# A decoder layer with 4-bit weights: attention head steps moved between ScalarE and VectorE, one instruction block from the heads to the end

## The chip, the cores and the metric

One Trainium2 chip; the program runs on its 8 cores, each of which computes 128 of the 1024 query rows. The metric is the device time in microseconds (us) of the slowest core, as a median over runs. TensorE (PE) multiplies matrices, VectorE (DVE), ScalarE (ACT) and GpSimd (POOL) work elementwise, SyncE (SP) issues the DMA transfers.

## The reference

Three sublayers, each with a residual and a layer norm: causal self-attention with rotary embedding (16 heads of 64, 512 keys), a quantised product with a context matrix, and a feed-forward with 4-bit weights and low-rank additions.

```python
x = _layernorm(x + attn(x, Wq, Wk, Wv, Wo))        # softmax((q k^T) / 8, causal) v, then @ Wo
x = _layernorm(x + matmul(fake_quant(x), fake_quant(ctx)))
  # fake_quant(a) = (clip(round(a / s + z), 0, 255) - z) * s
x = _layernorm(x + y3)
  # W = NF4[codes] * absmax, blocks of 64;  DM = 1024, DFF = 2752, low rank 16
  # y1 = x @ Wg + x @ ga @ gb;  y2 = x @ Wu + x @ ua @ ub;  x3 = relu(y1) * y2
  # y3 = x3 @ Wd + x3 @ da @ db
```

## The kernel before, in words

**The tiles.** The 4-bit weights come as 66 code tiles of 128x1024. Every core turns all of them into floats, and this work (the dequantisation) runs beside everything else from the first microsecond. A tile takes two *stages* (STAGES = 2). ScalarE applies four leaky slopes to it (`term`, line 203, all recorded at line 191), VectorE clamps it, adds the first term and adds the second (`step`: lines 227, 241, 250), GpSimd clamps another copy (258) and multiplies by the block scales (270). Buffers are double, so ScalarE's term for a tile waits for VectorE's step of the tile before, and GpSimd's product for line 250. Tiles 0 to 19 are weights of the down product; they are written to DRAM (`spill`) and come back late. Tiles 20 to 63 are gate and up weights, in the order in which TensorE uses them, and tiles 64 and 65 are the last of the down product. The ring holds 20 tiles, so 40 tiles are ready when the feed-forward begins; tile 40 can be written only when the first gate tile has been used (`weight_used`).

**The order is written out by hand.** Each engine has its own instruction queue, and the stages are placed in it between the other steps: `A_TILES` = 24 tiles lie beside the q, k, v projection (0 to 152 us), `B_TILES` = 10 beside the heads (152 to 247 us), `O_TILES` = 4 beside the output projection (247 to 269 us), `X_TILES` = 2 beside the cross stage (269 to 297 us), the last 26 beside the feed-forward.

**Heads** (`attention_phase`, 20 turns). In turn i, TensorE computes the scores of head i and adds the mask (693, 696), transposes the probabilities of head i-2 (702) and multiplies those of head i-3 with v (711). VectorE takes the maximum (827), scales and negates it (829), inverts the sum of head i-1 (834) and normalises the probabilities of head i-1 (836); each second turn it also copies a finished pair of heads out of PSUM (824) and rounds a context tile (806). ScalarE computes exp (771) and copies the transposed probabilities of head i-2 out of PSUM (777). GpSimd scales a context tile (659) and centres it into bf16 (665). Each turn carries one dequantisation stage.

**Output projection** (719). Eight slices of Wo, in 3 slots (`WO`); SyncE loads slice i when product i-3 is done (627), in pairs behind the code tiles that it feeds.

**Cross stage.** After the first norm (ln1) the input is quantised and transposed, then 756 multiplies it with the context. Beside that GpSimd builds `base`, the column term plus the residual (681), and adds the row term to it (684). VectorE then adds the product to it (883), and runs the second norm (ln2), whose last step is line 528. Stage 78 of the dequantisation stands before line 883, stage 79 behind the norm.

**Feed-forward** (`ffn_phase`, a new block: at its start all engines wait for one another). TensorE transposes the normed input (1035), ScalarE copies it out (1095). Then for each of six chunks, `gate_up(c, 0)` and `gate_up(c, 1)` (1005) of 8 products, each with its low-rank product (1011), relu on ScalarE (1084), the product of the halves on VectorE (`hidden`, 1117), a transposition (1018), and a copy (1090). Chunks 0 to 4 are 512 wide, chunk 5 is 256 wide and has one PSUM bank for both halves, so `gate_up(5, 1)` waits for `relu(5)`. Down products (1029) fill in from chunk 3 on, and most follow at the end. The lists `gate_ready`, `ready` and `turned` say behind which stage of the dequantisation (counted from stage 80) ScalarE does relu, VectorE `hidden`, and ScalarE the copy, of each chunk:

```python
gate_ready = [9, 13, 21, 29, 40, 51]
ready = [10, 17, 25, 34, 45, 52]
turned = [14, 22, 30, 39, 50, 52]
```

## Time and profile before

| | us |
|---|---|
| median of 3 runs (lowest to highest) | 469.04 (468.14 to 469.41) |
| the profiled execution | 468.2 |
| its span, core 6, the slowest | 466.3 |
| spans of cores 0 to 7 | 462.7, 456.8, 456.4, 464.4, 456.6, 463.1, 466.3, 458.3 |
| busy: PE, DVE, ACT, POOL | 372.9, 317.4, 313.4, 291.7 |

The span runs from the first to the last instruction of a core; 1.9 us of the execution lie outside it. No engine is busy all the time, and the bound changes from stage to stage, so the windows (busy time by stretch) and the timelines of each stage say more than the shares of the span. In the rows a bracket such as [2.21 <-DVE oT L824] is the idle time before the instruction and what ended it. Two matrix instructions stand for one float product, since each is run in two passes.

### The profile page before, as it was taken

Reading aid. Unit: us, or ns where it says so; the run is one execution under the profiler, and the core shown is the slowest. Engines: PE = TensorE matmul, PEld = TensorE weight load, DVE = VectorE, ACT = ScalarE, POOL = GpSimd, SP = SyncE. Lnnn points to the kernel's source line nnn. Section 1 sums busy time; section 2 is a strip of 40 time slices with the busy share of each in tenths; the row PEclk is TensorE's granted clock in tenths of the full one; section 3 lists DMA queues with packets and bytes.
Section 4 is the critical chain, followed back from the end, with each engine's and each line's share of the span. In section 5 each row is a group of like instructions: output and inputs, shape, how many; then the busy total and the mean of one; then the engine's idle time right before and its main releaser. Section 6 shows DMA issues by size and latency. Waiting matters only on the chain. (4 is left out here: it accounts for less than half of the span.)

```text
span 466.3 us, 4344 instructions; the slowest of 8 cores (456.4 to 466.3 us)
## 1 busy us (share of the span) xinstructions
PE 372.9 (80%) x1222; PEld 206.9 (44%) x1222; DVE 317.4 (68%) x374; ACT 313.4 (67%) x343; POOL 291.7 (63%) x161
## 2 busy tenths in 40 slices
PE   2999799699998987586757633498999998759993
PEld 1447345588786244253432211253444442434641
DVE  0276999994565689999979576387587877850003
ACT  0559777865898776566688642599899999850000
POOL 1256666866487398888786727378788798870000
PEclk9999899799999557978879866598999999779997
DMA  8999876899984698445244900475666342336601
GB/s 206 334 334 313 270 224 225 211 327 337 330 272 170 179 303 299 153 147 163 71 151 127 330 17 0 90 253 190 222 229 207 109 146 74 118 136 206 244 1 45
DMA packets 28600, 90.51 MB, mean 194 GB/s; under 512 B 4160, under 2 KB 5568, under 8 KB 28512
## 3 DMA queue, kind: packets, MB, share of 16 engines
q1 hardware_dynamic: 28576, 90.23, 61.0%
q8 instruction: 10, 0.16, 0.1%
q14 instruction: 14, 0.11, 0.1%
HBM read 76.58 MB, written 11.01 MB: 188 GB/s over the span
## 5 line engine op out<-in xcount | busy, mean ns | idle before, releaser
L270 POOL TENSOR_TENSOR ring<-ring,scale_rows 128x1024 f32<-128x1024 f32 x66 | 170.0, 2576 | 85.6 <-DVE ring L250 84.4
L250 DVE TENSOR_TENSOR ring<-term_b,sum 128x1024 f32<-128x1024 f32 x66 | 80.7, 1222 | 37.6 <-ACT term_b L191 33.3
L1005 PE MATMUL gu<-ring,x2T 128*128 128x512 f32 (+1 forms) x192 | 86.6, 608 | 13.4 <-ACT h L1084 7.1
L191 ACT ACTIVATE bent<-code,slope_bias 128x1024 f32<-128x1024 int32 x66 | 75.4, 1142 | 32.1 <-DMA code<-in_codes 26.3
L241 DVE SCALAR_TENSOR_TENSOR sum<-term_a,sum 128x1024 f32<-128x1024 f32 x66 | 80.4, 1218 | 23.9 <-ACT term_a L191 20.3
L258 POOL TENSOR_SCALAR sum<-code 128x1024 f32<-128x1024 int32 x66 | 75.3, 1141 | 21.4 <-DMA code<-in_codes 15.9
L227 DVE TENSOR_SCALAR clamp_a<-code 128x1024 f32<-128x1024 int32 x66 | 66.6, 1009 | 25.3 <-DMA code<-in_codes 22.5
L191 ACT ACTIVATE term_a<-bent,slope_bias 128x1024 f32<-128x1024 f32 x66 | 73.0, 1106 | 12.4 <-DVE sum L241 12.4
L191 ACT ACTIVATE bent<-bent,slope_bias 128x1024 f32<-128x1024 f32 x66 | 75.2, 1140 | 0.0
L191 ACT ACTIVATE term_b<-clamp_a,slope_bias 128x1024 f32<-128x1024 f32 x66 | 72.9, 1105 | 0.0
L429 PE MATMUL qkv_acc<-x_all,w_qkv_slots 128*128 128x512 f32 x128 | 59.2, 625 | 12.6 <-DMA x_all<-in_xT 9.1
L1005 PEld LDWEIGHTS gu<-ring,x2T 128*128 128x128 f32 x192 | 39.7, 213 | 57.7 <-issue 40.4
L424 PE MATMUL qkv_acc<-w_qkv_slots,x_all 128*128 128x256 f32 x256 | 58.0, 390 | 5.4 <-DVE v L460 4.5
L424 PEld LDWEIGHTS qkv_acc<-w_qkv_slots,x_all 128*128 128x128 f32 x256 | 50.0, 196 | 13.2 <-DVE v L460 4.7
L429 PEld LDWEIGHTS qkv_acc<-x_all,w_qkv_slots 128*128 128x128 f32 x128 | 25.5, 201 | 44.8 <-issue 41.0
L711 PE MATMUL out_ps<-probT,v 128*64 128x128 f32 x128 | 23.8, 347 | 13.2 <-DVE oT L824 13.2
L665 POOL TENSOR_SCALAR ctx_q<-ctx_raw 128x1024 bf16<-128x1024 f32 x8 | 29.5, 3682 | 0.7
L693 PE MATMUL o_acc<-ring,qT 64*128 64x512 f32 x32 | 25.1, 876 | 3.2 <-PEq L301 3.2
L711 PEld LDWEIGHTS out_ps<-probT,v 128*64 128x64 f32 x128 | 19.2, 180 | 17.4 <-issue 17.4
L1126 DVE TENSOR_TENSOR h<-x,y_first 128x512 f32<-128x512 f32 x1 | 0.7, 686 | 36.1 <-PE y_first L1075 36.1
L719 PE MATMUL o_acc<-wo_slots,oT 128*128 128x512 f32 x32 | 16.4, 661 | 6.6 <-DMA wo_slots<-in_w_o 5.7
L536 ACT ACTIVATE ln_rstd<-ln_rstd 128x1 f32<-128x1 f32 x3 | 0.6, 203 | 29.7 <-DVE ln_rstd L518 29.7
(112 smaller groups left out, 354.4 us busy)
## 6 DMA issues: line engine op xcount, KB each, us to landing
code<-in_codes SPq DMA_DIRECT2D x66, 512.0 KB, 7.2
w_qkv_slots<-in_w_qkv SPq DMA_DIRECT2D x24, 512.0 KB, 11.6
spill<-ring SPq DMA_DIRECT2D x20, 512.0 KB, 11.1
late<-spill SPq DMA_DIRECT2D x20, 512.0 KB, 5.0
ctx_raw<-in_ctx SPq DMA_DIRECT2D x8, 512.0 KB, 4.6
wo_slots<-in_w_o SPq DMA_DIRECT2D x8, 512.0 KB, 8.5
scale_rows<-in_scales SPq DMA_DIRECT2D x10, 256.0 KB, 4.2
x_all<-in_xT SPq DMA_DIRECT2D x4, 512.0 KB, 10.7
```

What stands on the lines that cost most here:

```text
L191: self.nc.scalar.activation(out, src, ACT.Prelu, bias=self.bias[:, j:j + 1], scale=scale, alpha=alpha).then_inc(done, 1)
L227: self.nc.vector.tensor_scalar(self.clamp_a[:, p % BUFS], self.code[:, p % CODES], CLAMP_A[1], CLAMP_A[0], ALU.min, ALU.max).then_inc(self ...
L241: self.nc.vector.scalar_tensor_tensor(out=total, in0=self.term_a[:], scalar=OFFSET, in1=total, op0=ALU.add, op1=ALU.add).then_inc(self.a_a ...
L250: self.nc.vector.tensor_tensor(self.ring[:, slot_of(p)], self.term_b[:], total, ALU.add).then_inc(self.b_added, 1)
L258: self.nc.gpsimd.tensor_scalar(self.sum[:, slot], src, CLAMP_B[1], CLAMP_B[0], ALU.min, ALU.max).then_inc(self.clamp_b_ready, 1)
L270: self.nc.gpsimd.tensor_tensor(slot, slot, rows, ALU.mult).then_inc(self.weight_ready, 1)
L424: last = nc.tensor.matmul(to, x_all[:, kt, t * P:(t + 1) * P], rows, start=begin and t % 2 == 0, stop=end and t % 2 == 1)
L429: last = nc.tensor.matmul(acc[:, BANKS[n][e]], cols, x_all[:, kt], start=begin, stop=end)
L665: nc.gpsimd.tensor_scalar(ctx_q[:, i], t, ROUND + 255.0, -(ROUND + QMID), ALU.min, ALU.add).then_inc(ctx_done, 1)
L693: nc.tensor.matmul(score[:, h % 2], qT[rows, h // 2], kT[rows, h // 2], start=True, stop=False)
L711: last = nc.tensor.matmul(out_ps[rows], v[:, j, h * HD:(h + 1) * HD], probT[:, h % 2, j], start=j == 0, stop=j == ST - 1)
L1005: last = nc.tensor.matmul(to, x2T[:, kt], tile[:, k * wide:(k + 1) * wide], start=kt == 0, stop=False)
```

## The change

Softmax's factor 1/8 is put into the rotary table of q, so VectorE's maximum is only negated, in the same instruction. ScalarE normalises the probabilities (`Copy` with a per-row scale) where it copied the transposed ones, and VectorE copies those out of PSUM. VectorE centres the context tiles right behind rounding them. ScalarE adds the row term to `base` in GpSimd's place. `Wo` gets a fourth slot (the storage of q), and its loads stand ahead of the code tiles in SyncE's queue, one each. Stage 78 moves behind the second norm on VectorE. The feed-forward shares the block of the attention: TensorE waits for the normed input, SyncE for the end of the cross product. In chunks 1 to 4 both low-rank products stand together, between the halves. Relu, `hidden` and the copies get other places, and the copy of the transposed input stands behind stage 82 in place of stage 80.

```diff
-WO = 3
+WO = 4
...
-        wo = sb("wo_slots", [P, WO, D])
+        wo_own = sb("wo_slots", [P, WO - 1, D])
+        wo = [wo_own[:, i] for i in range(WO - 1)] + [qT[:].rearrange("p c n -> p (c n)")]
...
             sp.wait_ge(turned_done, HEADS)
             sp.dma_start(x1[:], x).then_inc(x_landed, 16)
-            for i in range(O_TILES + X_TILES):
+            load_wo(WO - 1)
+            for i in range(O_TILES):
+                load_wo(WO + i)
...
+                deq.feed(sp, p + i)
 
         @block.gpsimd
         def _(pool):
                 pool.wait_ge(ctx_landed[i % 2], 16 * (i // 2 + 1))
                 t = ctx_raw[:, i % 2]
                 nc.gpsimd.tensor_scalar(t, t, qc[:, 5:6], qc[:, 3:4], ALU.mult, ALU.add).then_inc(ctx_scaled, 1)
-
-            def center_ctx(i):
-
-                pool.wait_ge(ctx_rounded, i + 1)
-                t = ctx_raw[:, i % 2]
...
                 deq.on_gpsimd(pool, A_TILES + i, A_TILES + i + 1)
-                if i < KT:
-                    center_ctx(i)
                 if i + 1 < KT:
                     scale_ctx(i + 1)
             p = A_TILES + B_TILES
             pool.wait_ge(x_ready, 1)
             pool.wait_ge(col_ready, 2)
             nc.gpsimd.tensor_tensor(base, col_term, x1[:], ALU.add).then_inc(base_step, 1)
...
                 last.then_inc(o_done, 1)
 
                 if i < HEADS:
                     act.wait_ge(neg_done, i + 1)
                     wait(act, turned_done, i - 2)
...
             nc.scalar.activation(sunk, q1[:], ACT.Copy, accum_out=q_sum).then_inc(q_summed, 1)
-            for stage in range(WO_END + 2, EARLY * STAGES):
+            deq.term(act, WO_END + 2)
+            act.wait_ge(row_ready, 1)
+            act.wait_ge(base_step, 1)
+            nc.scalar.activation(base, base, ACT.Identity, bias=row_term).then_inc(base_step, 1)
+            for stage in range(WO_END + 3, EARLY * STAGES):
                 deq.term(act, stage)
             ln2.root(act)
 
...
                 nc.vector.tensor_scalar(t, t, ROUND, ROUND, ALU.add, ALU.max).then_inc(ctx_rounded, 1)
+                dve.wait_ge(ctx_rounded, i + 1)
+                nc.vector.tensor_scalar(ctx_q[:, i], t, ROUND + 255.0, -(ROUND + QMID), ALU.min, ALU.add
+                                        ).then_inc(ctx_done, 1)
 
             def column_term(n):
                 dve.wait_ge(col_done, n + 1)
                     nc.vector.tensor_copy(oT[:, p], out_ps).then_inc(out_copied, 1)
...
-                    nc.vector.tensor_reduce(row_max[:, i:i + 1], score[:, i % 2], AX_X, ALU.max).then_inc(max_done, 1)
-                    dve.wait_ge(max_done, i + 1)
-                    nc.vector.tensor_scalar(row_max[:, i:i + 1], row_max[:, i:i + 1], -scale, None, ALU.mult
+                    nc.vector.tensor_reduce(row_max[:, i:i + 1], score[:, i % 2], AX_X, ALU.max, negate=True
                                             ).then_inc(neg_done, 1)
                 h = i - 1
...
-                    dve.wait_ge(inv_done, h + 1)
-                    nc.vector.tensor_scalar(prob(h), prob(h), row_sum[:, h:h + 1], None, ALU.mult
-                                            ).then_inc(norm_done, 1)
+                h = i - TRANSPOSE
+                if 0 <= h < HEADS:
+                    dve.wait_ge(turned_done, h + 1)
+                    wait(dve, pv_done, h - 1)
+                    nc.vector.tensor_copy(probT[:, h % 2], turned[:]).then_inc(turned_copied, 1)
                 if i % 2 == 1 and i // 2 < KT:
                     round_ctx(i // 2)
                 if i == HEADS:
             dve.wait_ge(q_summed, 1)
             dve.wait_ge(qc_step, 5)
             nc.vector.tensor_scalar(row_term, q_sum, mid_sum, qc[:, 9:10], ALU.add, ALU.mult).then_inc(row_ready, 1)
-            for stage in range(WO_END + 1, EARLY * STAGES - 1):
-                deq.step(dve, stage)
+            deq.step(dve, WO_END + 1)
             dve.wait_ge(base_step, 2)
             for n in range(2):
                 dve.wait_ge(acc_done, n + 1)
                                                op0=ALU.mult, op1=ALU.add).then_inc(y_added, 1)
                 dve.wait_ge(y_added, n + 1)
                 last = ln2.half(x1, n)
-            ln2.finish(dve, x1[:], x1[:], last)
-            deq.step(dve, EARLY * STAGES - 1)
-
-
+            ln2.finish(dve, x1[:], x1[:], last).then_inc(x2_ready, 1)
+            for stage in range(WO_END + 2, EARLY * STAGES):
+                deq.step(dve, stage)
...
-        gate_ready = [9, 13, 21, 29, 40, 51]
-        ready = [10, 17, 25, 34, 45, 52]
-        turned = [14, 22, 30, 39, 50, 52]
+        gate_ready = [12, 16, 23, 31, 39, 46]
+        ready = [13, 19, 27, 35, 43, 50]
+        turned = [17, 24, 32, 40, 47, 52]
...
+            sp.wait_ge(cross_added, 2)
             sp.dma_start(la[:], gu_lora_a).then_inc(la_landed, 16)
             sp.dma_start(lb[:], gu_lora_b).then_inc(lb_landed, 16)
...
+            def low_rank(c, m, first=False):
                 rows = slice(m * RP, (m + 1) * RP)
-                nc.tensor.matmul(gu_bank(c, m), tT[rows], lb[rows, c * BANK:c * BANK + CHUNKS[c]], start=False, stop=True
-                                 ).then_inc(gu_done, 1)
+                last = nc.tensor.matmul(gu_bank(c, m), tT[rows], lb[rows, c * BANK:c * BANK + CHUNKS[c]], start=first,
+                                        stop=not first)
+                if not first:
+                    last.then_inc(gu_done, 1)
 
...
+            pe.wait_ge(x2_ready, 1)
             for kt in range(KT):
...
             for c in range(1, NC - 1):
                 gate_up(c, 0)
+                bank_free(c, 1)
                 low_rank(c, 0)
+                low_rank(c, 1, first=True)
                 turn_h(c - 1)
                 if c >= 3:
                     down(by[3 * (c - 3):3 * (c - 2)], halves=(0,), start=0 if c == 3 else None)
-                gate_up(c, 1)
-                low_rank(c, 1)
+                gate_up(c, 1, begun=True)
...
-                act.wait_ge(gu_done, 2 * c + 1)
+                act.wait_ge(gu_done, 1 if c == 0 else c + 2)
...
-            deq.term(act, first)
+            for stage in range(first, first + 3):
+                deq.term(act, stage)
             act.wait_ge(x_turned, 1)
             for i in range(2):
                 nc.scalar.activation(x2T[:, 4 * i:4 * i + 4], x_ps[:, i], ACT.Copy, scale=UNIT).then_inc(x_copied, 1)
-            for stage in range(first + 1, first + 6):
+            for stage in range(first + 3, first + 7):
                 deq.term(act, stage)
             act.wait_ge(t_done, 1)
             nc.scalar.activation(tT[:], t_ps, ACT.Copy, scale=1.0 / UNIT).then_inc(t_copied, 1)
-            for stage in range(first + 6, end):
+            for stage in range(first + 7, end):
...
                 dve.wait_ge(relu_done, c + 1)
-                dve.wait_ge(gu_done, 2 * c + 2)
+                if 0 < c < NC - 1:
+                    dve.wait_ge(deq.weight_used, first_tile[c + 1])
+                else:
+                    dve.wait_ge(gu_done, 2 if c == 0 else NC + 2)
                 part = h[:, c % 2, 0:CHUNKS[c]]
                 nc.vector.tensor_tensor(part, part, gu_bank(c, 1), ALU.mult).then_inc(h_done, 1)
...
+            block = ctx.enter_context(nc.Block())
+            attention_phase(nc, ctx, block, deq, ident, ident_b, qT, kT, v, x1, mask, mask_landed, qc, scales_landed, small,
+                            ln1, ln2, y_added, x2_ready, x, w_o, ctx_dram)
+        ffn_phase(nc, ctx, block, ln3, y_added, x2_ready, deq, x1, ident, gu_lora_a, gu_lora_b, d_lora_a, d_lora_b, out)
...
-            "in_rope_k": rotary_table(0, S), "in_rope_q": rotary_table(first, T),
+            "in_rope_k": rotary_table(0, S), "in_rope_q": rotary_table(first, T, HD ** -0.5),
```

## Rows read from the trace of the kernel before

**Rows 1.** Window of the heads stage, core 6: length, busy us (instructions) of each engine, clock, DMA.
```profile
152.00:247.00 95.00, 69.41 (x256) 37.62 (x257) 85.66 (x118) 65.38 (x93) 72.39 (x36) 0.75 0.58 180
```

**Rows 2.** Timeline, VectorE in two turns of the heads: start us, length us.
```profile
187.43 0.28 DVE L824 COPY oT<-out_ps 128x128 f32<-128x128 f32 x1
...
188.60 1.29 DVE L836 TENSOR_SCALAR x<-x,row_sum 128x512 f32<-128x512 f32 x1
189.81 1.52 DVE L806 TENSOR_SCALAR ctx_raw<-ctx_raw 128x1024 f32<-128x1024 f32 x1
...
193.35 1.82 DVE L836 TENSOR_SCALAR x<-x,row_sum 128x512 f32<-128x512 f32 x1
195.09 1.52 DVE L227 TENSOR_SCALAR clamp_a<-code 128x1024 f32<-128x1024 int32 x1
...
197.67 0.27 DVE L824 COPY oT<-out_ps 128x128 f32<-128x128 f32 x1
```

**Rows 3.** Timeline, GpSimd in the same two turns.
```profile
192.54 2.34 POOL L270 TENSOR_TENSOR ring<-ring,scale_rows 128x1024 f32<-128x1024 f32 x1 [1.77 <-DVE ring L250]
194.97 3.68 POOL L665 TENSOR_SCALAR ctx_q<-ctx_raw 128x1024 bf16<-128x1024 f32 x1
```

**Rows 4.** Groups by line and form: count, busy us, mean ns, idle before.
```profile
L827 DVE TENSOR_REDUCE row_max<-o_acc 128x1 f32<-128x512 f32 x16 | 10.8, 678 | 1.4 <-PE o_acc L696 1.4
...
L659 POOL TENSOR_SCALAR ctx_raw<-ctx_raw,qc 128x1024 f32<-128x1024 f32 x8 | 9.8, 1226 | 7.1 <-DMA ctx_raw<-in_ctx 7.1
L777 ACT ACTIVATE probT<-turned 128x512 f32<-128x512 f32 x16 | 9.4, 588 | 2.0 <-PE turned L702 2.0
```

**Rows 5.** Windows, two turns on core 1 (first) and on core 6.
```profile
194.90:205.10 10.20, 10.20 (x30) 5.54 (x29) 10.06 (x14) 6.60 (x11) 8.28 (x5) 0.50 0.47 153
...
184.60:194.90 10.30, 6.89 (x33) 3.47 (x32) 10.16 (x14) 6.70 (x11) 8.36 (x5) 1.00 0.49 172
```

**Rows 6.** Timeline, TensorE in the heads, core 6.
```profile
198.09 1.94 PE L711 MATMUL out_ps<-probT,v 128*64 128x128 f32 x8 [2.21 <-DVE oT L824]
```

**Rows 7.** Timeline, TensorE in the output projection; then the page's DMA issues.
```profile
247.00 5.42 PE L719 MATMUL o_acc<-wo_slots,oT 128*128 128x512 f32 x12 [0.91 <-DVE ctx_raw L810]
...
262.01 7.08 PE L719 MATMUL o_acc<-wo_slots,oT 128*128 128x512 f32 x12 [3.20 <-DMA wo_slots<-in_w_o]
...
wo_slots<-in_w_o SPq DMA_DIRECT2D x8, 512.0 KB, 8.5
```

**Rows 8.** Timeline of TensorE, GpSimd and VectorE in the cross stage.
```profile
277.92 6.01 PE L756 MATMUL o_acc<-ctx_q,q1T 128*128 128x512 bf16 x16 [0.54 <-DVE q1T L873]
...
281.86 3.71 POOL L684 TENSOR_SCALAR v<-v,small 128x1024 f32<-128x1024 f32 x1 [1.97 <-DVE small L877]
...
287.86 0.74 DVE L883 SCALAR_TENSOR_TENSOR x<-o_acc,qc,v 128x512 f32<-128x512 f32 x1
...
292.38 0.81 DVE L528 TENSOR_SCALAR x<-x,ln_mv,ln_rstd 128x1024 f32<-128x1024 f32 x1
```

**Rows 9.** Timeline, TensorE across the block boundary.
```profile
297.10 1.94 PE L1035 MATMUL gu<-ident,x 128*128 128x128 f32 x8 [13.17 <-PEq L542]
300.35 8.58 PE L1005 MATMUL gu<-ring,x2T 128*128 128x512 f32 x16 [1.30 <-ACT x2T L1095]
```

**Rows 10.** Timeline, TensorE, low-rank products: a pair of chunk 0, one alone of chunk 1.
```profile
317.81 1.13 PE L1011 MATMUL gu<-gu_lora_b,gu_lora_t 32*128 32x512 f32 x4
...
329.21 1.12 PE L1011 MATMUL gu<-gu_lora_b,gu_lora_t 32*128 32x512 f32 x2
```

**Rows 11.** Timeline near the feed-forward's end: ScalarE one tile apart, then GpSimd and TensorE.
```profile
381.99 1.15 ACT L191 ACTIVATE bent<-bent,slope_bias 128x1024 f32<-128x1024 f32 x1
...
386.15 1.15 ACT L191 ACTIVATE bent<-bent,slope_bias 128x1024 f32<-128x1024 f32 x1
...
408.61 2.73 POOL L270 TENSOR_TENSOR ring<-ring,scale_rows 128x1024 f32<-128x1024 f32 x1 [1.63 <-DVE ring L250]
...
414.85 5.93 PE L1005 MATMUL gu<-ring,x2T 128*128 128x256 f32 x16 [5.40 <-ACT h L1084]
```

62 lines of the change are left out of this document (26 added, 36 removed).

## The prediction

> **What bounds the kernel now.** I read the spans by core first: core 6 is the slowest with 466.3 us, and its execution took 468.2, 0.8 less than the median. Then the windows, to see which engine fills which stage. In the heads VectorE is busy for 85.66 of 95 us, TensorE for 69.41 at a granted clock of 0.75 [rows 1]. The timeline shows more: in steady state two turns take 10.24 us (187.43 to 197.67) and VectorE runs from one operation into the next [rows 2]. The normalisations take 1.29 and 1.82 us, and the second ends just after GpSimd's product of 192.54 to 194.88 [rows 2, 3]. So VectorE sets the pace, partly by what it loses beside GpSimd. The output projection takes 22.1 us (247.00 to 269.09) for eight slices of 1.81 (5.42 / 3); the rest is waiting for slices of Wo [rows 7]. In the cross stage the product ends at 283.93, yet line 883 starts at 287.86, behind GpSimd's row term of 281.86 to 285.57 and stage 78; the norm ends at 293.19, and TensorE starts only at 297.10, with the block [rows 8, 9]. In the feed-forward ScalarE needs 4.16 us a tile (381.99 to 386.15), TensorE runs out of tiles towards the end, and its last gate product waits 5.40 us for relu(5) [rows 11]. Behind that, TensorE is the chain to the end.
>
> **Heads.** Off VectorE in two turns: the normalisations, 1.21 and 1.74 us from their start to the next start [rows 2], and two small negations, about 0.1 together. Onto it: two copies of 128x512 from PSUM, priced by the maximum, which reads the same shape from PSUM in 0.68 [rows 4], 0.6 from start to start; and the centring, 0.7 to 0.8 if GpSimd is quiet (line 528 has the same width, 0.81 [rows 8]) and 1.52 as the rounding is now [rows 2]. What GpSimd does in that time matters. It loses 3.68 of centring, and keeps the product 2.34, the scaling 1.2 [rows 3, 4] and a clamp of about 1.1: it is quiet from about 5 us behind the start of its product. Laid out from the start of an even turn: maximum, inverse, copy to 1.5; the clamp, held until the product ends at 2.5, to 3.1; line 241 to 4.2; pair copy, maximum, inverse, copy to 5.9; rounding and centring, with GpSimd quiet, to 7.3; line 250 to 8.4. That is 1.8 less than 10.24. Six pairs of turns (4 to 15) are in steady state: 11.0. The column sums no longer wait for GpSimd's last centring, and the first turns have little less: 2 more. From this goes TensorE's clock: two turns at clock 0.50 fill 10.20 us with its work, at 1.00 only 6.89 of 10.30 (33 instructions for 30) [rows 5]. The clock fell to 0.50 around a gap of 2.21 us before 198.09 [rows 6], when it waited for VectorE. The gaps become shorter, so I expect one low phase or two, about 2 us. **Heads: 11 us**, with bounds 1 (every pair at 10.2) and 16 (pairs of 7.7). ScalarE gives up a copy of 0.59 [rows 4] for a normalisation from SBUF of 0.6 to 1.1; with 1.1 it has 6.7 + 1.0 = 7.7 of 8.4 us, so it costs nothing while VectorE is the cover.
>
> The GpSimd cover is where a rule is to be weighed. The clamp of 195.09 started inside the centring (194.97 to 198.65) and ended at 196.61, before it, whereas the normalisation of 193.35 did wait for the end of GpSimd's product [rows 2, 3]. The Trainium skill's page "SBUF — State Buffer", section "Who interferes with whom", says that a VectorE operation in a 2-port mode and a GpSimd instruction exclude each other for the whole instruction. By it, the eight centrings would free 3.7 us each, some 29 in place of 11; the row of 195.09 contradicts it for the centring, and the row of 193.35 agrees.
>
> **Output projection.** Four slices are there at its start (7.2 us of work). Slice 4 is issued after product 0 (+1.8), the others every 1.8 us. At the median 8.5 us to landing [rows 7] they land at 10.3, 12.1, 13.9, 15.7, and the stage ends at 17.5; with quicker loads at 14.5. But SyncE now holds the code tile 37 behind slice 4: it is issued at +1.9, some 8 us later than before, and ScalarE wants it at about +5.4. Landing at 7.5 to 10.4 it shifts the last step that VectorE must do before the residual (line 250 of tile 37) from +15 to +17 or +20. I take 17.1. **5 us**, between 2 and 7.6.
>
> **Cross stage.** GpSimd's 3.71 goes from the path; ScalarE adds the term behind stage 78, from about 282.8 to 283.9 (a 1024-wide operation takes 1.15 [rows 11]), as the product ends. So line 883 starts at 284.0, 3.9 earlier, and the norm (5.33 from there [rows 8]) ends at 289.3. TensorE then transposes at once, but the copy for it stands behind stage 82 on ScalarE. That stage needs VectorE's stages 78 and 79, which are now behind the norm: clamp and line 241 of tile 39 to 291.2, ScalarE's term to 292.3, four more of its operations at 1.04 to 296.4, the copies to 297.5. The products start there, in place of 300.35 [rows 9]: 2.85, not the 7.8 that the removed block suggests. Tile 40 waits for the first used gate tile, so the dequantisation moves with this; with a wait for codes that goes, because SyncE starts ten microseconds earlier, it is 3.9 ahead.
>
> **Feed-forward.** The pair of low-rank products of chunk 0 takes 1.13 us for four instructions, one alone 1.12 for two [rows 10]: side by side they run at once, 4 x 1.06 = 4.2 off TensorE. I cost this at nothing at the end: TensorE waits for tiles 60 and 61. Relu(0) now stands behind stage 92, at about 322.4 (stages at 2.08), and TensorE is done at 316.1 (297.5 + 8.5 + 2.0 + 7.1 + 1.1): an idle time of 6.8, longer than before. Adding TensorE's work from 322.9 (eight halves of 7.1, which is 16 instructions at the pace of 12 in 5.42 [rows 7], four pairs of 1.1, four transpositions of 0.5, two down groups of 2.6, 1.5 for the low clock) gives 393 for the start of chunk 5, against 397.2 for tile 61, the second of its first half. So there are some 2 us to spare. Then relu(5) stands behind stage 126 in place of 131. Tile 63 was ready at 411.34 [rows 11], now 407.4; the half product and the low-rank one end at 410.0. Before it was 421.4 (414.85 + 5.93 + 0.6). What follows, 45 us, does not change. **Cross and feed-forward: 11.4 us**, between 7 and 13.
>
> **Sum.** 11 + 5 + 11.4 = 27.4. The execution of 468.2 becomes 440.8, the median of 469.0 becomes 441.6.
>
> **Rivals.**
> - *TensorE's low clock becomes the bound of the heads.* For it: a pair at 0.50 needs 10.2 [rows 5], so VectorE's time is given back there. Against it: core 6 had whole pairs at 1.00 [rows 5], and the new order leaves TensorE shorter gaps. Heads 2 in place of 11: 450.6. Chance 0.18.
> - *The codes behind the Wo slices stall the dequantisation,* and the projection ends at +21 to +22: 446. Chance 0.13.
> - *Rounding and centring both meet GpSimd.* Each then costs 1.5, a pair 10.0, heads 3: 449.6. By the same rule of "SBUF — State Buffer" either side can be the one that is held. Chance 0.07.
> - *The shared block gives nothing,* as ScalarE's copy comes no earlier than before: 445.5. Chance 0.07.
> - *Slower:* TensorE's idle 6.8 us before relu(0) leaves the feed-forward at the low clock. The first gate half took 8.58 with part of it low [rows 9]; at 1.2 GHz throughout it is 14.2 in place of 7.1, 14.2 more a chunk. From two chunks on the gain is gone; with two and a half it is 477. Against it: behind relu(0) TensorE has work without a gap for some 70 us. Chance 0.03.
> - *Better:* pairs of 7.7, projection at 14.5: 434 to 436. Chance 0.10.
>
> **The numbers.** The forecast has 0.42. The range 434 to 452 takes in the better case and the four milder rivals; two of these together and the slower case are left out. A measurement of this kernel can tell about 0.3%, 1.4 us, from no change. All cases but the slower one lie beyond it: faster 0.95, same 0.02, slower 0.03.
>
> **What would show it.** Two turns of 8.4 us in VectorE's timeline, with the clamp held behind GpSimd's product, and rounding and centring at about 0.7 each; TensorE's granted clock in the heads above 0.75. The projection 17 us long, with TensorE's residual wait on DMA. Line 883 directly behind the product; the copy of the input 8 us behind the norm. An idle time of about 7 us before relu(0), none of 5.4 before the last gate product. If pairs stay at 10 with TensorE full, the first rival holds; if ScalarE waits for codes at tile 37, the second. The prediction is wrong if the heads give less than 5 or the feed-forward less than 7.

## The result, and the profile after

The changed kernel takes 452.0 us (median of four runs, 450.1 to 455.2), the kernel before 468.6 beside it (467.1 to 469.4): ratio 0.966, 95% interval 0.959 to 0.973. That is 16.6 us gained where 27.4 were predicted; 452.02 lies 0.02 outside the range, whose end is 452.0. On which side of that end it falls is chance; what has to be explained are the 10.8 us. In some of the later runs whole dies show a lower granted clock, so there the stages are compared on named cores with their clock, and whole times are read through their ratio to the kernel before, run on the same chip.

The profiled execution took 453.5 us; core 6 is again the slowest. The list of spans by core, two of its lines:

```profile
core 5: 437.4 us, clock 0.892
core 6: 451.6 us, clock 0.877
```

Fourteen microseconds lie between two cores that run the same program, so one core's stages are a poor measure of an edit, and so is one core's stage in the kernel before: its output projection is 18.2 to 22.5 us long over the cores (16.1 to 21.8 after). I took six points from the timelines of all eight cores in both traces: the first row maximum, the first product with Wo, 1.0 us behind the start of the last one, the first gate product, the start of the last low-rank product, and the end. The stages between them in us (mean of eight cores, then core 6):

| stage | before | after | difference | predicted | core 6 before | core 6 after |
|---|---|---|---|---|---|---|
| start to first maximum | 153.7 | 155.7 | +2.0 | 0 | 154.9 | 156.6 |
| heads | 91.7 | 82.2 | -9.5 | -11 | 92.1 | 82.7 |
| output projection | 19.8 | 18.9 | -0.9 | -5 | 22.5 | 20.9 |
| cross stage, to first gate product | 30.8 | 28.0 | -2.8 | -2.85 | 30.8 | 27.9 |
| first gate to last low-rank product | 119.2 | 113.8 | -5.4 | -8.55 | 120.7 | 116.2 |
| to the end | 45.3 | 45.6 | +0.3 | 0 | 45.3 | 47.3 |
| span | 460.6 | 444.1 | -16.5 | -27.4 | 466.3 | 451.6 |

**Heads.** The window of the heads (as [rows 1]), VectorE in two turns and the wait behind them (as [rows 2]), and GpSimd's product with the clamp beside it (as [rows 3]):

```profile
154.90:239.30 84.40, 70.86 (x257) 38.25 (x257) 71.99 (x110) 67.39 (x94) 45.21 (x27) 0.72 0.62 203
```

```profile
187.80 0.27 DVE L816 COPY oT<-out_ps 128x128 f32<-128x128 f32 x1
...
188.66 0.67 DVE L829 COPY probT<-turned 128x512 f32<-128x512 f32 x1
189.25 0.67 DVE L795 TENSOR_SCALAR ctx_raw<-ctx_raw 128x1024 f32<-128x1024 f32 x1
189.96 0.69 DVE L797 TENSOR_SCALAR ctx_q<-ctx_raw 128x1024 bf16<-128x1024 f32 x1
...
195.93 0.28 DVE L816 COPY oT<-out_ps 128x128 f32<-128x128 f32 x1
198.03 0.69 DVE L819 TENSOR_REDUCE row_max<-o_acc 128x1 f32<-128x512 f32 x1 [1.82 <-PE o_acc L682]
...
203.26 1.77 DVE L227 TENSOR_SCALAR clamp_a<-code 128x1024 f32<-128x1024 int32 x1
```

```profile
202.12 2.35 POOL L270 TENSOR_TENSOR ring<-ring,scale_rows 128x1024 f32<-128x1024 f32 x1 [5.05 <-DVE ring L250]
```

The copy of 0.67, rounding and centring of 0.67 and 0.69 are as foreseen, and so is the held clamp of 1.77 (it is of a later pair; in the pair shown the clamp takes 0.68), and these two turns take 8.13 us (187.80 to 195.93). VectorE is busy for 72.0 of 84.4 us, not 85.7 of 95. But the seven intervals between pair copies are 11.2, 8.1, 10.1, 8.0, 8.1, 8.4 and 7.4, where before all but the last were 10.2: the first and the third are long. What happens there, SyncE's request of the context tile, GpSimd, VectorE and TensorE in order, then the clock:

```profile
163.95 0.44 SPq L629 DMA_DIRECT2D ctx_raw<-in_ctx  x1
```

```profile
179.26 1.20 POOL L657 TENSOR_SCALAR ctx_raw<-ctx_raw,qc 128x1024 f32<-128x1024 f32 x1 [4.31 <-DMA ctx_raw<-in_ctx]
```

```profile
180.49 0.69 DVE L795 TENSOR_SCALAR ctx_raw<-ctx_raw 128x1024 f32<-128x1024 f32 x1 [1.30 <-POOL ctx_raw L657]
```

```profile
185.83 0.66 PE L688 MATMUL turned<-ident,mask 128*128 128x128 f32 x4 [1.48 <-ACT mask L762]
188.22 1.94 PE L697 MATMUL out_ps<-probT,v 128*64 128x128 f32 x8 [1.73 <-DVE oT L816]
```

```profile
187.80:195.90 8.10, 7.68 (x24) 0.50 0.33 112
195.90:206.10 10.20, 9.32 (x37) 0.79 0.83 280
```

The context tile is requested at 163.95 and lands some 15 us later, at 179.2. (Before, it was requested at 168.70 and was there when GpSimd came to it at 178.18: asked for 5 us earlier, it lands no earlier.) GpSimd stands 4.31 us for it, VectorE waits for GpSimd, and TensorE for ScalarE (1.48) and VectorE (1.73). Behind these gaps TensorE's granted clock is 0.50 (1.2 GHz), and at 198.03 it is VectorE that waits for TensorE. On all eight cores the first interval is 10.0 to 12.0, with GpSimd's wait for the context 3.1 to 5.1. The third is 10.1 on four cores (0, 4, 5, 6: granted clock in it 0.75 to 0.80) and 8.4 to 9.1 on the others (0.99 to 1.00).

**Output projection** (as [rows 7]): TensorE, the issues of SyncE's queue, and the stage's window:

```profile
239.29 5.42 PE L705 MATMUL o_acc<-wo_slots,oT 128*128 128x512 f32 x12 [0.91 <-DVE ctx_raw L802]
...
247.49 1.95 PE L705 MATMUL o_acc<-wo_slots,oT 128*128 128x512 f32 x4 [1.07 <-DMA wo_slots<-in_w_o]
250.21 1.96 PE L705 MATMUL o_acc<-wo_slots,oT 128*128 128x512 f32 x4 [0.76 <-DMA wo_slots<-in_w_o]
254.47 3.34 PE L705 MATMUL o_acc<-wo_slots,oT 128*128 128x512 f32 x4 [2.31 <-DMA wo_slots<-in_w_o]
257.61 2.23 PE L705 MATMUL o_acc<-qT,oT 128*128 128x512 f32 x4
```

```profile
241.30 0.33 SPq L623 DMA_DIRECT2D wo_slots<-in_w_o  x1
241.75 0.35 SPq L156 DMA_DIRECT2D code<-in_codes  x1
243.02 0.32 SPq L623 DMA_DIRECT2D wo_slots<-in_w_o  x1
243.45 0.40 SPq L156 DMA_DIRECT2D code<-in_codes  x1
244.73 0.33 SPq L623 DMA_DIRECT2D wo_slots<-in_w_o  x1
```

```profile
239.30:260.20 20.90, 16.40 (x32) 0.92 0.77 249
```

Three waits for slices are still there, and the last two slices take 3.34 and 2.23 us in place of 1.81 (granted clock 0.71 from 254.4 to 260.2).

**Cross stage** (as [rows 8, 9]) and the ring of waits behind it: VectorE, TensorE, ScalarE.

```profile
274.61 0.75 DVE L874 SCALAR_TENSOR_TENSOR x<-o_acc,qc,v 128x512 f32<-128x512 f32 x1 [1.00 <-ACT v L780]
...
279.14 0.81 DVE L528 TENSOR_SCALAR x<-x,ln_mv,ln_rstd 128x1024 f32<-128x1024 f32 x1
...
291.92 1.22 DVE L250 TENSOR_TENSOR ring<-term_b,sum 128x1024 f32<-128x1024 f32 x1 [7.24 <-PE gu L1001]
```

```profile
280.01 1.97 PE L1036 MATMUL gu<-ident,x 128*128 128x128 f32 x8 [6.12 <-DVE x L528]
288.10 9.27 PE L1001 MATMUL gu<-ring,x2T 128*128 128x512 f32 x16 [6.12 <-ACT x2T L1098]
...
313.79 10.07 PE L1001 MATMUL gu<-ring,x2T 128*128 128x512 f32 x16 [6.41 <-ACT h L1086]
...
386.52 1.97 PE L1001 MATMUL gu<-ring,x2T 128*128 128x256 f32 x8 [2.65 <-POOL ring L270]
...
400.79 2.97 PE L1001 MATMUL gu<-ring,x2T 128*128 128x256 f32 x8 [2.36 <-POOL ring L270]
```

```profile
293.23 1.12 ACT L191 ACTIVATE term_b<-clamp_a,slope_bias 128x1024 f32<-128x1024 f32 x1 [4.15 <-DVE ring L250]
...
324.95 0.60 ACT L1086 ACTIVATE h<-gu 128x512 f32<-128x512 f32 x1 [2.48 <-PE gu L1009]
```

From the norm's end (279.95) to the first gate product are 8.15 us; the prediction had 8.2. In that time three engines wait in a ring: ScalarE's term for VectorE's sum (4.15), that sum for the first used gate tile (7.24), and the gate product for ScalarE's copies (6.12). **Feed-forward** (as [rows 9, 11]): the wait of 5.40 ahead of the last gate half is gone, the idle time ahead of relu(0) is 6.41 (predicted 6.8), and the gate half behind it takes 10.07 us where 8.6 were foreseen (7.1 and 1.5 for the low clock). The windows of that idle time and of the half:

```profile
307.40:313.80 6.40, 0.01 (x1) 0.66 0.70 214
313.80:323.90 10.10, 10.10 (x18) 0.71 0.76 235
```

### The profile page after: what moved, and what is told of

It is laid out like the page before. It is cut to its first block and busy times, and to the rows that moved or that the text cites. A ratio compares the mean times of both kernels' runs of the same rounds, so it can differ in the third digit from the quotient of the medians.

```text
span 451.6 us, 4313 instructions; the slowest of 8 cores (437.4 to 451.6 us)
## 1 busy us (share of the span) xinstructions
PE 372.2 (82%) x1222; PEld 206.4 (46%) x1222; DVE 307.1 (68%) x366; ACT 316.7 (70%) x344; POOL 261.1 (58%) x152
## 5 line engine op out<-in xcount | busy, mean ns | idle before, releaser
L1001 PE MATMUL gu<-ring,x2T 128*128 128x512 f32 (+1 forms) x192 | 84.3, 595 | 19.7 <-POOL ring L270 7.2
L258 POOL TENSOR_SCALAR sum<-code 128x1024 f32<-128x1024 int32 x66 | 75.8, 1149 | 21.8 <-DMA code<-in_codes 16.7
L227 DVE TENSOR_SCALAR clamp_a<-code 128x1024 f32<-128x1024 int32 x66 | 71.3, 1081 | 24.3 <-DMA code<-in_codes 24.3
L429 PE MATMUL qkv_acc<-x_all,w_qkv_slots 128*128 128x512 f32 x128 | 61.0, 641 | 13.5 <-DMA x_all<-in_xT 7.1
L1001 PEld LDWEIGHTS gu<-ring,x2T 128*128 128x128 f32 x192 | 38.0, 202 | 63.7 <-issue 41.9
L1029 PE MATMUL gu<-late,hT 128*128 128x512 f32 x40 | 21.7, 644 | 0.0
L1029 PE MATMUL y_first<-late,hT 128*128 128x512 f32 x40 | 19.9, 595 | 0.0
L657 POOL TENSOR_SCALAR ctx_raw<-ctx_raw,qc 128x1024 f32<-128x1024 f32 x8 | 12.4, 1548 | 10.0 <-DMA ctx_raw<-in_ctx 10.0
```

Source lines behind the costliest of these rows:

```text
L227: self.nc.vector.tensor_scalar(self.clamp_a[:, p % BUFS], self.code[:, p % CODES], CLAMP_A[1], CLAMP_A[0], ALU.min, ALU.max).then_inc(self ...
L258: self.nc.gpsimd.tensor_scalar(self.sum[:, slot], src, CLAMP_B[1], CLAMP_B[0], ALU.min, ALU.max).then_inc(self.clamp_b_ready, 1)
L429: last = nc.tensor.matmul(acc[:, BANKS[n][e]], cols, x_all[:, kt], start=begin, stop=end)
L1001: last = nc.tensor.matmul(to, x2T[:, kt], tile[:, k * wide:(k + 1) * wide], start=kt == 0 and not begun, stop=begun and kt == KT - 1)
L1029: last = nc.tensor.matmul(y_ps[i], hT[:, f], tile[:, i * BANK:(i + 1) * BANK], start=start == i and f == fs[0], stop=False)
```

## The experiments

All start from the changed kernel unless it is said otherwise. "Mean" is the mean of the eight cores in the stages of the table above.

| run | edit | us | ratio to before (95%) | what the stages show |
|---|---|---|---|---|
| changed | | 452.0 | 0.966 (0.959 to 0.973) | table above |
| e1 | kernel before + heads part | 457.6 | 0.977 (0.972 to 0.983) | heads 81.4 |
| e2 | Wo: 3 slots, old order | 449.1 | 0.960 (0.955 to 0.965) | projection 19.1 |
| e3 | Wo: 7 slices resident | 444.7 | 0.951 (0.945 to 0.956) | projection 14.4, cross 29.7 |
| e4 | copies of x2T first | 447.4 | 0.956 (0.950 to 0.963) | cross 23.1, feed-forward 116.0 |
| e5 | own block again | 458.7 | 0.975 (0.968 to 0.981) | cross 33.0 |
| e6 | old places of relu | 455.4 | 0.972 (0.969 to 0.974) | feed-forward 119.2 |
| e7 | relu(0), relu(1) earlier | 450.7 | 0.961 (0.958 to 0.964) | feed-forward 112.0 |
| e8 | unused products in two gaps | 451.6 | 0.963 (0.961 to 0.965) | cross 30.9, feed-forward 112.8 |
| e9 | low-rank not side by side | 473.0 | none (cores at clock 0.80) | feed-forward 113.2 to 129.5 |
| e10 | Wo slices 0 to 2 later | 463.9 | 0.968 (0.960 to 0.976) | heads 78.8 |
| e11 | e3, e4, e10, earlier places | 456.0 | 0.959 (0.957 to 0.962) | 275 to 281 behind the start on cores 4 to 7 |
| e12 | e11 + two operations ahead | 444.6 | 0.935 (0.931 to 0.938) | heads 79.7, projection 15.9, cross 23.4, feed-forward 114.7 |
| e13 | e7 + low-rank not side by side | 468.0 | 0.984 (0.979 to 0.989) | see below |
| e14 | e7 + Wo slices later | 460.0 | 0.966 (0.960 to 0.972) | heads 78.6 |

The kernel before took 467.4 beside e1 to e4, 468.9 beside e5 to e8, and 476 beside e9 to e14. The start to the first maximum is 152.4 to 155.9 in the mean over e1 to e8 and 160.1 to 163.7 over e9 to e14, though e2 to e9 and e13 have the changed kernel's code up to that point: the 2.0 us that the changed kernel seemed to lose there lie inside this spread.

### The heads part alone (e1)

```
-                if i < KT:
-                    center_ctx(i)
...
-                    nc.scalar.activation(probT[:, h % 2], turned[:], ACT.Copy).then_inc(turned_copied, 1)
+                    nc.scalar.activation(prob(h), prob(h), ACT.Copy, scale=row_sum[:, h:h + 1]).then_inc(norm_done, 1)
...
+                    nc.vector.tensor_copy(probT[:, h % 2], turned[:]).then_inc(turned_copied, 1)
```

> The kernel before with only the heads' part of the change (normalisation on ScalarE, turned copies and centring on VectorE, the scale folded into the rotary table). Over the eight cores the changed kernel's heads (first maximum to first product with Wo) are 82.2 us long in the mean, against 91.7 before. Theory 1: this comes from the heads' part alone and the stages behind it keep their length, so heads 82 to 83 and a time of 459 (468.6 - 9.5). Theory 2: the loads of Wo and codes that lie beside the heads don't come earlier with them, so the output projection takes back some of it: it grows from 19.8 to 22 or more, and the time is 462.

Heads 81.4 in the mean, and the stages behind them keep their length (19.2, 30.8, 119.3, 45.3 against 19.8, 30.8, 119.2, 45.3). 9.9 us gained in time (467.4 to 457.6). Theory 1 holds: the heads' gain is their own and is not given back.

### The projection (e2, e3)

```
 e2
-WO = 4
+WO = 3
...
+                for i in range(WO + 2 * i, min(WO + 2 * i + 2, KT)):
+                    load_wo(i)
 e3
-WO = 4
+WO = 7
...
+        wo = [wo_own[:, i] for i in range(3)] + [qT[:].rearrange("p c n -> p (c n)"), deq.ring[:, RING - 2],
+                                                 deq.ring[:, RING - 1], v[:, 3]]
...
+                        sp.wait_ge(score_done, 12)
+                        load_wo(4)
```

> The changed kernel with three slots for Wo and the old order of its loads (codes first, then two slices). Theory 1: the fourth slot and the loads one by one are worth what the eight cores show, 19.8 - 18.9 = 0.9: the output projection is 20 long in the mean, the time 453. The prediction's theory: they are worth 5, the projection is 24 and the time 457. Theory 3: they are worth nothing, because the loads take turns on a DMA that is full: 452 or less.

> The changed kernel with seven slices of Wo in memory before the projection starts (two more in slots of the ring that held the keys of finished heads, one in the last quarter of v), so that only the eighth waits for a slot. Theory 1: the projection is bound by landings alone; eight slices at 1.81 are 14.5, so it is 14.5 to 15.5 long in place of 18.9, and the time is 448. Theory 2: the transfers are already bound by bandwidth there, so that the slices land as late as before and the projection stays above 17.5: 451.

With the part undone the projection is 19.1 long, with it 18.9: it is worth nothing that these runs can tell, and the time is not higher without it. (In the profiled executions the mean span of e2 is 3.5 us shorter; 2.3 of them lie ahead of the first maximum and 0.9 in the heads, where both run the same code.) With seven slices resident it is 14.4 on each of the eight cores, eight products without a gap. TensorE on core 5 of e3:

```profile
238.07 5.42 PE L712 MATMUL o_acc<-wo_slots,oT 128*128 128x512 f32 x12 [0.91 <-DVE ctx_raw L809]
243.33 1.88 PE L712 MATMUL o_acc<-qT,oT 128*128 128x512 f32 x4
245.04 3.60 PE L712 MATMUL o_acc<-ring,oT 128*128 128x512 f32 x8
```

So what lengthens the stage is the waiting for slices that are requested inside it: one in e3, four in the changed kernel, five in e2. Between four and five no difference is seen. Of the 4.5 us that e3 saves in this stage, 1.7 come back in the cross stage: the residual now waits for VectorE's stages up to 75 (on core 5 it starts at 254.1, the last product ends at 252.1).

### The copies of the turned input first (e4)

```
-            for stage in range(first, first + 3):
-                deq.term(act, stage)
             act.wait_ge(x_turned, 1)
...
-            for stage in range(first + 3, first + 7):
+            for stage in range(first, first + 7):
```

> The changed kernel with ScalarE's two copies of the turned input ahead of stage 80, not behind stage 82. Theory 1: ScalarE and VectorE stand still in a ring of waits (ScalarE 4.15 for VectorE's sum, VectorE 7.24 for the first used gate tile, TensorE 6.12 for the copies); the first gate product starts 3.9 us earlier, and with it the whole dequantisation and the end: 448. Theory 2: the dequantisation sets the pace from the norm's end on, whatever TensorE does; its tile 63 comes at most 1 us earlier, TensorE waits longer ahead of relu(0), and the time is 451 to 452.

The first gate product starts 4.9 us earlier behind the projection's end (23.1 in place of 28.0). TensorE on core 6:

```profile
268.86 8.71 PE L1001 MATMUL gu<-ring,x2T 128*128 128x512 f32 x16 [1.17 <-ACT x2T L1096]
...
296.50 8.54 PE L1001 MATMUL gu<-ring,x2T 128*128 128x512 f32 x16 [8.92 <-ACT h L1086]
```

The feed-forward grows by 2.2 (TensorE now waits 8.92 ahead of relu(0)), so 2.7 are left; the intervals of the two ratios (0.956 and 0.966) overlap. Both theories have a part: the ring of waits was real, and the dequantisation takes back nearly half. One reason is seen on ScalarE, which now stands still for 3.88 us ahead of the copies.

### The block (e5)

```
-            block = ctx.enter_context(nc.Block())
+            block = front.enter_context(nc.Block())
...
+        block = ctx.enter_context(nc.Block())
         ffn_phase(nc, ctx, block, ln3,
```

> The changed kernel with a block of its own for the feed-forward again; ScalarE's order of work stays as changed. Theory 1: behind the end of the second norm VectorE has its stages 78 and 79 (4.4 us) to do before the new block opens, and only then come ScalarE's three stages (6.2) and two copies (2.1), so the first gate product starts 12.5 to 13 us behind the norm's end in place of 8.15, and all that follows is 4.5 later: cross stage 32.4 in the mean, time 456. Theory 2 (the rival that the shared block gives nothing): ScalarE's copies come no later than they do now, cross stage 28, time 451.

Cross stage 33.0 (expected 32.4). On core 6 the norm ends at 276.7 and TensorE's first work behind the new block starts 5.8 us later:

```profile
282.51 1.95 PE L1036 MATMUL gu<-ident,x 128*128 128x128 f32 x8 [11.10 <-PEq L1151]
289.90 9.22 PE L1001 MATMUL gu<-ring,x2T 128*128 128x512 f32 x16 [5.45 <-ACT x2T L1098]
```

With ScalarE's new order the shared block is worth 5 us of this stage. Against the kernel before (30.8, with GpSimd's row term still in it, and the copies right behind stage 80) e5 is 2.2 longer: the new order behind a block of its own would be a loss.

### The places in the feed-forward (e6, e7)

```
 e6
-        gate_ready = [12, 16, 23, 31, 39, 46]
+        gate_ready = [9, 13, 21, 29, 40, 51]
 e7
+        gate_ready = [10, 15, 23, 31, 39, 46]
```

`ready` and `turned` go with it: in e6 to their values before, in e7 to 11 and 16 for chunk 0.

> The changed kernel with the places of relu, product and turned copy as they were before (relu(0) behind stage 89 in place of 92, relu(5) behind 131 in place of 126). Theory 1: relu(5) at its late place keeps the last gate half waiting for some 5 us behind tile 63, so first gate product to last low-rank product is 119 in the mean in place of 113.8, and the time is 456. Theory 2: what the feed-forward gained came from the low-rank products side by side and relu(0)'s place means nothing: 114 to 115 in the mean, time 451.

> The changed kernel with relu(0) two stages earlier (behind 90) and relu(1) one (behind 95), the others as changed. TensorE's idle time ahead of relu(0) falls from 6.4 to 2.2 us. Theory 1: ScalarE then no longer waits 1.0 to 2.5 us for the low-rank product ahead of relu(1), and the cores that took 115 to 116 join those at 112.7, because their codes come in time: 112.7 in the mean, time 1 lower, 450. Theory 2: the dequantisation sets the pace whatever TensorE does there, and the longer feed-forward of some cores has another cause: 113.8 in the mean, unchanged time.

With the old places the feed-forward is 119.2 in the mean, what it was before the change, and the last gate half waits for relu(5) again (core 3 of e6):

```profile
401.75 6.22 PE L1001 MATMUL gu<-ring,x2T 128*128 128x256 f32 x16 [4.63 <-ACT h L1086]
```

So the 5.4 us that the feed-forward gained come from the places, all of them. The row of relu(5) is where a wait comes back; which place is worth how much was not run one by one. With relu(0) and relu(1) earlier the mean is 112.0: 1.8 that the changed kernel left lying in its 6.4 us of idle time.

### TensorE's clock in the gaps (e8)

```
+            for _ in range(9):
+                nc.tensor.matmul(spare, ident[:], x1[:, 0:BANK], start=True, stop=True)
             pe.wait_ge(x_copied, 2)
...
+            for _ in range(12):
+                nc.tensor.matmul(spare, ident[:], x1[:, 0:BANK], start=True, stop=True)
```

> The changed kernel with 9 unused products (128x512, into the bank of h_turned) in TensorE's wait ahead of the first gate product, and 12 in its wait ahead of relu(0). They are no part of the result. Theory 1 (TensorE's clock): with work in the gaps the granted clock is 1.00 when the gate halves start, they take 7.1 us each (now 9.3 to 9.8 and 8.6 to 10.1), relu(1) waits less, and the feed-forward falls to 112.7 on every core: 1 less in the mean, time 450. Theory 2: the dequantisation hides all of it, and the mean stays at 113.8. Theory 3: the extra work holds up the copies or the gate products by a microsecond or more: 453.

TensorE on core 6 of e8:

```profile
276.96 10.03 PE L1040 MATMUL h_turned<-x,ident 128*128 128x512 f32 x18
286.82 7.03 PE L1001 MATMUL gu<-ring,x2T 128*128 128x512 f32 x16
...
303.79 10.57 PE L1053 MATMUL h_turned<-x,ident 128*128 128x512 f32 x24
314.20 7.03 PE L1001 MATMUL gu<-ring,x2T 128*128 128x512 f32 x16
```

With work in the gaps both gate halves take 7.03 us at clock 1.00, where they took 9.27 and 10.07. The feed-forward is 112.7 or 112.8 on seven cores and 113.4 on one, in place of 112.6 to 116.2: the cores that had been longer were so through the low clock. That the first gate product starts later here does not explain it: in e5 it starts later still, and the feed-forward is 112.8 to 115.5. But I had sized the extra products by one instruction each, and each takes two (x18 and x24): the first nine fill 10.03 us, not the 6.1 of the gap, and the first gate product comes 2.9 later in the mean. Theories 1 and 3 both hold in part, and the time is the same.

### The low-rank products (e9, e13)

```
-                low_rank(c, 1, first=True)
...
-                gate_up(c, 1, begun=True)
+                gate_up(c, 1)
+                low_rank(c, 1)
```

> The changed kernel with the two low-rank products of chunks 1 to 4 each behind its own gate half again. Theory 1 (the prediction's): side by side they take 4.2 us off TensorE, and that is worth nothing at the end, because TensorE waits for tiles 60 to 63; the idle time ahead of the first half of chunk 5 (2.65) goes, the first to last product of the feed-forward stays at 113.8 in the mean, the time at 452. Theory 2: TensorE has no 4.2 to spare behind its idle times of 6.1 and 6.4, the last halves start later, and the mean becomes 115.5 to 118, the time 454 to 456.

> The kernel of the earlier relu places (112.0 from first gate to last low-rank product in the mean, 110.3 behind the first product for tile 63) with the low-rank products of chunks 1 to 4 each behind its own gate half again. Theory 1 (the prediction's): 4.2 us more work for TensorE is hidden, because TensorE waits 2.65 and more for tile 60 and 61; 112.0 to 112.5 in the mean and the same time as with the earlier places. Theory 2: TensorE's slack behind relu(0) is smaller than 4.2, ScalarE waits for the later products ahead of its relus, and the mean grows by 1.5 or more, to 113.5 to 116, the time by as much.

In e13 the feed-forward is 111.5 to 112.9 on the six cores with clock 0.84 and above, as in e7 (111.1 to 113.5, 112.0 in the mean): the side-by-side order is worth nothing there, as the prediction had it. On cores 6 and 7 (0.81) it is 125.3 and 124.5, whereas e14, which keeps the products side by side, has 119.0 to 119.6 on its four cores at 0.80 to 0.82. Windows of the feed-forward on core 6 of e13, then of e14:

```profile
292.20:417.50 125.30, 123.48 (x270) 0.81 0.45 146
```

```profile
290.40:410.00 119.60, 118.13 (x270) 0.80 0.46 153
```

There TensorE is busy to 99% and is the bound itself, and the same edit is worth 5 to 6 us. e9 against e10 says the same with the changed places: about 129 against 123.4 on cores at that clock. (Both pairs of runs differ also in when Wo is loaded, stages ahead of this one.) Theory 1 of e9 can be read only on its two cores at 0.95 and 0.96 over the feed-forward: 113.2 and 113.8, as expected (116.6 on two at 0.92). Theory 1 of e13 holds on six cores and theory 2 on two.

### The slices of Wo out of the heads' start (e10, e14)

```
-                    if p - A_TILES < WO - 1:
-                        load_wo(p - A_TILES)
+                    if turn in (8, 10, 12):
+                        load_wo((turn - 8) // STAGES)
```

> The changed kernel with the loads of Wo's slices 0 to 2 issued in turns 8, 10 and 12 in place of 0, 2 and 4, where DMA is 89 to 100% busy. Now the first pair of turns is 10.0 to 12.0 us long on every core (VectorE waits 1.2 to 3.2 for a scaled context tile), and the third is 8.4 to 10.2 at TensorE's low clock, behind the gap of that wait. Theory 1: with DMA free of 1.5 MB the context tile is there, the first pair is 8.1 to 8.5, TensorE has no gap there, and the third pair is 8.1 too: heads 78 to 79 in the mean in place of 82.2, time 448. Theory 2: TensorE is at its low clock from the start of the heads, and the first pair is bound by it at 10.2; the heads are 81, time 451. Theory 3: the slices then lie in the way of codes or come too late for the projection, and the time is unchanged.

> The kernel of the earlier relu places with Wo's slices 0 to 2 loaded in turns 8, 10 and 12. Theory 1: the first pair of turns is 8.0 to 9.1 in place of 10.0 to 12.0, the heads 78.8 in the mean in place of 81.4 to 82.2, and the time 2.5 to 3 lower than with the earlier places alone, ratio 0.955. Theory 2: the heads are shorter, but the projection starts with its slices late, grows by as much, and the time is unchanged: ratio 0.961.

The first interval between pair copies is now 8.0 to 9.1 on all cores of both runs, where it was 10.0 to 12.0 (9.2 to 12.7 in e1 to e9 and e13), and GpSimd's wait for the context inside it, 2.3 to 5.7 us in all those runs, is at most 1.5. The third is 8.0 to 8.8 on 15 of the 16 cores; behind the first, one interval of 9.6 or more is left on 4 of 16 cores, where the changed kernel has one on four of eight. Heads 78.8 and 78.6 in the mean in place of 82.2 (81.1 in e9, on the chip of e10, and 82.1 in e13, on the chip of e14; 80.8 to 82.1 in e2 to e8); the projection stays at 19.2 and 18.4. Theory 1 holds for the stage. Whether it is the bytes or the place in SyncE's queue that the slices took from the context tiles was not separated. The ratios (0.968 and 0.966, where theory 1 of e14 had 0.955, and 463.9 us in e10, where theory 1 had 448) don't show it: in these runs the feed-forward of two to four cores is bound by TensorE at its low clock, and the slowest core is one of them.

### All together (e11, e12)

e11 joins e3, e4, e10 and places one to three stages earlier. e12 adds:

```
+            deq.first_bend(act, EARLY + 1)
+            deq.second_bend(act, EARLY + 1)
             act.wait_ge(x_turned, 1)
```

> The changed kernel with seven slices of Wo resident, slices 0 to 2 loaded in turns 8, 10 and 12, ScalarE's copies of the turned input ahead of stage 80, and relu, product and turned copy one to three stages earlier for chunks 0 to 4. Theory 1: the gains lie in different stages and add up: heads 79 in the mean, projection 14.4, cross stage 25 (with VectorE late by 1.7 for the residual), first gate to last low-rank product 113.5, tail 45.3; with a start of 154 and 6 between the mean and the slowest core 437 to 438. Theory 2: the dequantisation, which nothing here shortens, takes back what the projection gives (VectorE's stages are the bound there) and the feed-forward grows to 116: 442.

> The combination of before, and in addition ScalarE does the first two operations of tile 41 in the 3.9 us in which it waits for the turned input, so that two fewer of its operations stand behind the copies. By the stages that the combination showed on its undisturbed cores: start 154, heads 79, projection 14.4, cross stage 24.8, feed-forward 114.3 - 2.1 = 112.2, tail 45.3, together 430 in the mean, 6 more on the slowest core and 1 around it: Theory 1, ScalarE is the bound of the feed-forward from the copies on: 437, ratio to the kernel before 0.933 (the changed kernel: 0.966). Theory 2, the feed-forward is bound by something else behind the copies (codes, or TensorE with its two low phases): it stays at 114.3, 439, ratio 0.938. Theory 3, the DMA traffic that was moved out of the heads' start is given back later: ratio 0.95 or more.

In e11 cores 0 to 3 ran at clock 0.81, so its time (456.0 for the expected 437 to 438) says little of the sum; on cores 4 to 7 the stages are 78.9, 14.4, 24.8, 114.4 and 45.3, as expected of theory 1 but for a feed-forward 0.9 longer. e12 has ratio 0.935 (0.931 to 0.938), against 0.966 (0.959 to 0.973) for the changed kernel: by its ratio it beats both kernels, and the interval takes in the 0.933 of theory 1 and the 0.938 of theory 2. (444.6 us where 437 to 439 were expected: the sum started from 154, and the first maximum is at 160.1 here.) Its cross stage is 23.4, and ScalarE waits 1.66 where it waited 3.88 (core 3):

```profile
274.26 1.08 ACT L1105 ACTIVATE x2T<-gu 128x512 f32<-128x512 f32 x2 [1.66 <-PE gu L1043]
```

But two of its stages are longer than expected. The projection is 15.9 in the mean, not 14.4: TensorE has no gap there, but on core 0 its granted clock is 0.87, and a slice takes up to 2.28 us, where it took 1.88 in e3. The feed-forward stays at 114.7, not 112.2; on core 3 ScalarE waits 3.35 us for the product ahead of relu(5), so at TensorE's clock there (0.89) that place is too early. This much of theory 2 holds.

## Why the prediction was wrong

The direction was right, the sum 10.4 us too large (441.6 against 452.0; by the spans of core 6, 14.7 gained for 27.4, 12.7 too much). In the means over the cores the output projection is short of its forecast by 4.1, the feed-forward by 3.1 and the heads by 1.5; the start is 2.0 longer, which is no term of the forecast and no more than the spread of that stretch. Term by term:

- **Heads, 11: measured 9.5** (10.3 in e1). The step that failed is "Six pairs of turns in steady state: 11.0". The pair of 8.4 is right, a little too long (8.03 to 8.14 undisturbed), but two of six are not in steady state: over the cores the first takes 11.2 and the third 9.5, and the six together give 7.4. The edges gave the 2 that I had for them, and the 2 for the clock were too little. VectorE had been the cover of GpSimd and of the context loads; with shorter turns the same bytes are asked for in less time, at a DMA share of 0.92 to 0.94, and a context tile is late. I had named no wait for DMA in the heads at all, though [rows 4] show GpSimd waiting 7.1 us for the context already. The price with the low clock that follows the gap is 3.4 us of heads by e14 against e13 and 2.3 by e10 against e9, each pair on one chip. The rival of TensorE's clock is seen in the third interval on four cores (10.1), as a consequence and not as the bound throughout. The rival in which GpSimd holds rounding and centring is seen in part: on core 6 the centrings of 162.15 and 181.22, whose context tiles came late, take 1.41 us each, the one between them (170.69) 0.69.
- **Output projection, 5: measured 0.9, and about nothing by e2,** below the lower bound of 2. Two steps failed. I let the refills land 8.5 us behind their issue in a row 1.8 us apart; they were issued 1.7 apart but landed at 247.4, 250.1 and 254.4, that is 6.1, 7.1 and 9.7 us later and 2.7 and 4.3 apart, in a stage that moves 249 GB/s, with a load of codes between each two. That it is these code loads which stretch them was not run by itself. The fourth slot takes one slice of five out of the stage, and nothing is gained; with one slice left in it (e3) the waits are gone. And I started from 22.1 us of core 6, where the mean of eight cores is 19.8: a part of what I meant to gain was that core's bad luck, which falls on other cores in other runs. The rival of the stalled codes shows as a wait of 1.31 us on VectorE (248.62) and does not decide, since VectorE then waits 1.61 us for the last product.
- **Cross stage, 2.85: measured 2.8,** with line 883 (now 874) waiting 1.00 us for ScalarE's term and the norm's end to the first gate product at 8.15. The block is what carries it (e5). The rival that the shared block gives nothing is refuted.
- **Feed-forward, 8.55: measured 5.4** (4.5 on core 6). The places give the 5.4 that relu(5)'s row showed (e6); the low-rank products give nothing at full clock (e13), as costed. Behind the first gate product I had 112.5; five cores have 112.6 to 113.0, the other three 114.1 to 116.2. The mis-sized step is "1.5 for the low clock": the first gate half took 9.27 where I had 8.5, and the one behind relu(0) 10.07 where I had 7.1 + 1.5. Over the cores the split is the same: that half takes 8.6 to 8.9 on the five cores and 10.0 to 10.1 on the three, where ScalarE then stands 2.4 to 2.5 us ahead of relu(1) in place of 1.0 to 1.3. On core 6 it later stood 1.54 for codes, too, which moves all tiles that follow. The same core ended with a last gate half at low clock, and its tail is 2.0 longer. The slower case had this mechanism, as a clock that never rises; here it rose after each half. And here too I started from the slowest core (120.7 against 119.2). Of the 3.1 that are missing in the mean that is 1.5, and the low clock 1.0 (e8: 112.8 for 113.8); the rest, some 0.6, stays open. The prediction called itself wrong if the feed-forward gives less than 7: this stage alone gives 5.4, cross stage and feed-forward together 8.2 of 11.4.
- **The sum.** Each rival was priced alone. What happened is a part of two of them (the low clock in the heads, and the low clock behind relu(0)), a projection that gains nothing, and a wait that I had not named; "two of these together" was what I left out of the range.

On GpSimd beside VectorE: GpSimd's product of 202.12 ends at 204.47 and the clamp of 203.26 ends behind it, at 205.03. By the Trainium skill's page "SBUF — State Buffer", section "Who interferes with whom", a VectorE instruction in a 2-port mode and a GpSimd one exclude each other for the whole instruction; for the product the trace agrees again. For the centring the estimate by that rule was some 29 us over eight tiles, and the measurement decides against it: the heads gave 9.5, and 10.3 in e1.

**Open:** why one interval at the low clock remains in the heads on a quarter of the cores when the context tiles are in time; and why the third interval is at the low clock on four cores only, though three of the others had the longer gap ahead of it (2.4 to 3.4 us of TensorE).

## What to carry to other kernels

Take stage lengths from all cores before you price an edit: the slowest core is the one whose waits happened to be longest, and that excess is not yours to remove. When an engine's stage gets shorter, ask which transfers had been hidden by its length, and move those that are not due away from those that are. Here one more slot gained nothing for refills that are requested inside a stage that DMA fills (18.9 against 19.1 us), and three more loaded ahead of it gained all the waiting (14.4); count the bytes that leave the stage.

## What the runs showed of the hardware that I had not expected

- What an idle time of 6 us costs TensorE lies in part behind its end: the gate half that follows takes 8.6 to 10.1 us over the cores (10.07 at a granted clock of 0.71 on core 6), and 7.03 at 1.00 when unused products fill the gap (e8).
- With cores at a clock of 0.80 to 0.81 over the feed-forward, this kernel changes its bound: TensorE is busy to 99% of it and work that is free on the cores at 0.94 to 0.97 costs 5 to 6 us (e13, e14).
- The stretch up to the heads took 152 to 156 us in the mean in e1 to e8 and 160 to 164 in e9 to e14, on other chips: a difference larger than what most single edits here are worth. Why it is longer there stays open.
